# Attention in class order, and the last stage's first tiles brought in before attention has ended

## What was changed

Three numbers are now kept for every place in the class order, as bytes: the sample's slot in stage A's output, its slot in the class order, and the sample itself. They are computed at the start by seven further VectorE instructions and one more matrix product. Stage B takes its samples in this order: x, the modulation rows, the bias, and the masks are addressed by the unpacked bytes. The masks, fetched in stage A, go by one transfer for each sample instead of two for each four. The strengths' divisors (`modden`) are permuted by a matrix product and computed on VectorE instead of GpSimd.

At the end of stage B, SyncE loads the first three tiles of stage C ahead of its last two stores, TensorE turns the first of them before its last step of B, and ScalarE and VectorE split it there. The marks that let stage C's first gelu and first residual go on come when all stores of B have landed.

```diff
+        def ranked(eng, which, i):
+            words = rank_bytes[:, :, :].rearrange("p w b -> p (w b)").bitcast(I32)
+            word = eng.value_load(words[0:1, bass.ds(i + which * NQ, 1)])
+            limit = (QS + A_SLOTS - 1, C_SLOTS - 1, B - 1)[which]
+            return [nc.s_assert_within(eng.compute_val((word >> (8 * q)) & 255), 0, limit,
+                                       skip_runtime_bounds_check_because="each byte is a slot or a sample's number")
+                    for q in range(QS)]
...
@@ stage A, SyncE: piece_in(g)
-                sp.wait_ge(s["mask_in"], g * 32)
-                for b2 in range(2):
-                    sp.dma_start(mask8[b2 * S:(b2 + 1) * S, bass.ds(n * PAIRS, PAIRS), :],
-                                 inp["mask_Bx1xSxS_bk0"][bass.ds(n * QS, QS)].rearrange("(a b) o q k -> b q (a o) k", b=2)[b2])\
+                sp.wait_ge(s["mask_in"], g * (16 * QS))
+                for j, b in enumerate(ranked(sp, 2, n)):
+                    sp.dma_start(mask8[(j % 2) * S:(j % 2 + 1) * S, bass.ds(n * PAIRS + j // 2, 1), :],
+                                 inp["mask_Bx1xSxS_bk0"][bass.ds(b, 1)].rearrange("a o q k -> q (a o) k"))\
                         .then_inc(s["mask_in"], 16)
...
@@ stage B, SyncE
+                    of = ranked(sp, 2, i + 1)
                     sp.wait_ge(s["b_added"], 2 * i + 2)
-                    load_bias(sp, i + 1)
+                    load_bias(sp, of)
...
-                    src = slots(sp, slot_i, 0, (i + 2) * QS, A_SLOTS - 1)
+                    src = ranked(sp, 0, i + 2)
...
-            for i in range(NQ - 2, NQ + 3):
+            for i in range(NQ - 2, NQ + 1):
                 b_step(i)
-            sp.wait_ge(s["b_out"], NQ * (16 * QS))
+            sp.wait_ge(s["b_pv"], 2 * NQ)
+            sp.wait_ge(s["b_out"], (NQ - 3) * (16 * QS))
+            for g in range(LEAD):
+                if g:
+                    sp.wait_ge(s["c_x_in"], g * 16)
+                sp.dma_start(x_ring[:, g, :].rearrange("p (a d) -> p a d", a=PAIRS),
+                             l2_out[g * QS:(g + 1) * QS].rearrange("(a b) s d -> (b s) a d", b=2))\
+                    .then_inc(s["c_x_in"], 16)
+            b_step(NQ + 1)
+            b_step(NQ + 2)
...
@@ TensorE, end of stage B
-            for i in range(NQ - 1, NQ + 3):
-                b_step(i)
+            for i in range(NQ - 1, NQ + 2):
+                b_step(i)
+            c_turn(0)
+            b_step(NQ + 2)
...
@@ ScalarE, start of stage C
+            c_xhi(0)
             act.activation(warm[:, 1:2], k("freq"), ACT.Gelu)
             act.sem_inc(s["c_gelu"], 1)
-            c_xhi(0)
+            act.wait_ge(s["b_out"], (LEAD + 1) * (16 * QS))
...
@@ VectorE, start of stage C
-            dve.wait_ge(s["c_x_in"], 16)
             dve.memset(zeros[:, :, :], 0.0).then_inc(s["c_blank"], 1)
-            for t in (hid_h, hid_l):
-                dve.memset(t[:, last2, :].bitcast(F32), 0.0).then_inc(s["c_blank"], 1)
-            dve.memset(yout[:, :, :], 0.0).then_inc(s["c_centred"], 1)
-            dve.wait_ge(s["c_blank"], 3)
+            c_xlo(0)
+            b_step(NQ + 2)
+            dve.wait_ge(s["b_out"], NQ * (16 * QS))
+            dve.wait_ge(s["c_blank"], 1)
+            dve.sem_inc(s["c_centred"], 1)
             dve.sem_inc(s["c_split"], 1)
             dve.sem_inc(s["c_res"], 1)
-            c_xlo(0)
```

More of the change, by code:

```diff
@@ L176, in build @@
         dst_bytes = sb("dst_bytes", [1, C_TILES + 2, QS], U8)
-        slot_i = sb("slot_i", [1, 2, B], I32)
+        rank_bytes = sb("rank_bytes", [1, 3, B], U8)
+        rank = sb("rank", [P, 1])
+        cum = sb("cum", [P, E])
+        safe_in = sb("safe_in", [P, 1])
         piece_i = sb("piece_i", [1, 1, A_TILES + 1], I32)
@@ L282, in build @@
         last_f = yout[0:1, :, :].rearrange("p a d -> p (a d)")[:, E * (A_TILES + 1):(E + 1) * (A_TILES + 1)]
+        in_order = hflat[:, 1536:1536 + B]
+        lower = hflat[:, 1664:1664 + E * E].rearrange("p (e f) -> p e f", e=E)
         srow = hflat[0:1, 1024:1024 + A_SLOTS]
@@ L389, in load_quad, with load_bias, load_ada @@
                               of[bass.ds(n, 1)].rearrange("a s d -> (a s) d")).then_inc(sem_in, 16)
-        def load_bias(eng, i):
-            for p in range(PAIRS):
-                for b2 in range(2):
[L394 to L403, removed]
+        def load_bias(eng, of):
+            for j, n in enumerate(of):
+                eng.dma_start(bias[(j % 2) * S:(j % 2 + 1) * S, j // 2, :].rearrange("q (h k) -> q h k", h=NH),
+                              inp["fside_Bx16xSxS_0"][bass.ds(n, 1)].rearrange("a h q k -> q (a h) k"))\
+                    .then_inc(s["b_bias_in"], 16)
+        def load_ada(eng, of):
+            for j, n in enumerate(of):
+                eng.dma_start(ada[(j % 2) * S:(j % 2 + 1) * S, j // 2, :],
+                              emb_dram[bass.ds(n, 1), :].to_broadcast([S, 2 * D])).then_inc(s["b_ada_in"], 16)
         def bounds(eng, which, e):
@@ L438, in _ @@
             sp.dma_start(gw1_in, inp["L2_cond_gate_w1"]).then_inc(s["small_in"], 16)
-            sp.dma_start(safety, inp["condB_safetyscore"].partition_broadcast(P)).then_inc(s["small_in"], 16)
+            sp.dma_start(safe_in[:, :], inp["condB_safetyscore"].rearrange("(b o) -> b o", o=1)).then_inc(s["small_in"], 16)
             sp.dma_start(gw2_t[:, :], inp["L2_cond_gate_w2"].rearrange("o n -> n o")).then_inc(s["small_in"], 16)
@@ L513, in _ @@
             a_store(n_a)
-            first = slots(sp, slot_i, 0, 0, A_SLOTS - 1, 2)
+            first = ranked(sp, 0, 0)[0:2]
             sp.wait_ge(s["a_out"], apart(sp, (n_a + 1) * 16))
             sp.wait_ge(s["a_x_in"], apart(sp, (n_a + 2) * (16 * QS)))
-            load_quad(sp, [n + QS for n in first], l0_out, s["b_x_in"])
+            load_quad(sp, first, l0_out, s["b_x_in"])
             sp.wait_ge(s["emb_out"], 16)
@@ L526, in b_load_x @@
                     sp.wait_ge(s["b_norm"], i)
-                load_quad(sp, [n + QS for n in src], l0_out, s["b_x_in"])
+                load_quad(sp, src, l0_out, s["b_x_in"])
             def b_load_w(i):
@@ L537, in b_load_ada @@
                     sp.wait_ge(s["b_xm"], i)
-                load_ada(sp, i)
+                load_ada(sp, ranked(sp, 2, i))
             def b_store(i, dst):
@@ L555, in b_step @@
                 if among(i, -3):
-                    dst = slots(sp, slot_i, 1, (i - 3) * QS, C_SLOTS - 1)
+                    dst = ranked(sp, 1, i - 3)
                     b_store(i - 3, dst)
@@ L581, in c_store @@
                 store_quad(dst, ring(y_ring, (j + 1) % 4), out, sem_out)
[L583 to L588, removed]
             n_c = total(sp, 1)
@@ L615, in _ @@
                     .then_inc(s["routed_ps"], 1)
+            pe.wait_ge(s["routed"], 4)
             for which in range(2):
-                last = pe.matmul(ps[0:1, 6, which * B:(which + 1) * B], slot_of[:, which:which + 1], ident,
-                                 start=True, stop=True)
-            last.then_inc(s["routed_ps"], 1)
+                pe.matmul(ps[0:1, 6, which * B:(which + 1) * B], slot_of[:, which:which + 1], in_order,
+                          start=True, stop=True)
+            pe.matmul(ps[0:1, 6, 2 * B:3 * B], k("sample"), in_order, start=True, stop=True).then_inc(s["routed_ps"], 1)
             pe.wait_ge(s["cols_here"], 16)
@@ L667, in _ @@
             pe.wait_ge(s["turned"], 4)
+            pe.wait_ge(s["setup_act"], 2)
+            pe.matmul(ps[:, 5, 0:B], safety, in_order, start=True, stop=True).then_inc(s["routed_ps"], 1)
             for c in range(4):
@@ L889, in b_step @@
                     b_fc2(i - 1, 0)
-            pe.wait_ge(s["setup_act"], 3)
+            pe.wait_ge(s["setup_act"], 4)
             pe.wait_ge(s["ada_w_in"], 32)
@@ L925, in _ @@
                 b_step(i)
-            for i in range(NQ - 1, NQ + 3):
-                b_step(i)
-            pe.wait_ge(s["c_w_lo"], NQ)
             def c_turn(g):
@@ L934, in c_turn @@
                 turn(xin, xT).then_inc(s["c_xT"], 1)
+            for i in range(NQ - 1, NQ + 2):
+                b_step(i)
+            c_turn(0)
+            b_step(NQ + 2)
+            pe.wait_ge(s["c_w_lo"], NQ)
             def c_first(c, g):
@@ L970, in _ @@
             pe.wait_ge(s["c_out_rows"], 3)
-            c_turn(0)
             for c in range(len(FIRST)):
@@ L1015, in _ @@
             act.activation(uvt, ps[0:2 * R, 4, 0:D], ACT.Copy).then_inc(s["turned"], 1)
-            act.activation(safety, safety, ACT.Exp, scale=-1.0).then_inc(s["setup_act"], 1)
+            act.activation(safe_in[:, :], safe_in[:, :], ACT.Exp, scale=-1.0).then_inc(s["setup_act"], 1)
+            act.wait_ge(s["setup_act"], 1)
+            act.activation(safety, safe_in[:, :].to_broadcast([P, P]), ACT.Copy).then_inc(s["setup_act"], 1)
             act.activation(warm[:, 0:1], k("freq"), ACT.Gelu)
@@ L1071, in _ @@
```

(35 more changed lines are left out.)

## The program it belongs to

```python
x = L0(x, expert[b])        # one of 8 experts: 256 -> 1024 gelu -> 256, residual, layer norm
x = L1(x, mask, bias, t)    # modulated layer norm, 16-head attention, 256 -> 1024 -> 256
x = L2(x, safety[b])        # x + strength[b] * response(x), low-rank, gated
out = {0: nr, 1: tsr, 2: sr}.get(condition[b], zeros)(x)   # 2, 2 or 3 dense layers, gelu
x = layer_norm(x + out) * gamma + beta
```

## The kernel as it stood

| | |
|---|---|
| time, median of 3 runs | 1681.51 us (1681.46 to 1684.53) |
| the profiled execution: time, span | 1681.8 us, 1679.9 us |
| mean granted TensorE clock | 0.965 |
| TensorE matmul busy | 1548.1 us, 92% of the span |
| VectorE, ScalarE, GpSimd busy | 1213.2, 981.4, 928.2 us |
| x tile loads of stage A, issue to landing (median) | 2.1 us for 64 KB |
| TensorE's share of the chain that ended last | 74% |

### Its profile

One profiled execution on the slowest core, in us unless ns is written; L12 is line 12 of the kernel. 1 busy time (PEld: TensorE's weight loads), 2 busy tenths in 40 slices (PEclk: granted clock), 3 DMA queues, 4 the chain that ended last, 5 costly groups with the idle time before them and its releaser, 6 DMA issues.

```text
span 1679.9 us, 48104 instructions
## 1 busy us (share of the span) xinstructions
PE 1548.1 (92%) x15353; PEld 1477.7 (88%) x15354; DVE 1213.2 (72%) x2614; ACT 981.4 (58%) x1891; POOL 928.2 (55%) x853
## 2 busy tenths in 40 slices
PE   5999999999986799999999999999999999689995
PEld 4998998898875799999999999999999998688994
DVE  5677777767774778787878787878777777279764
ACT  3555655655542566656665657566666665356663
POOL 6466556646645565656565646465656563057533
PEclk8999999999995999999999999999999999799998
DMA  7232132133125343434352424343434340134322
GB/s 269 89 97 86 58 96 96 46 102 95 43 61 109 61 82 66 88 63 91 59 96 58 97 58 93 63 89 67 85 70 83 72 79 15 26 106 125 94 62 62
DMA packets 241783, 136.74 MB, mean 81 GB/s; under 512 B 158143, under 2 KB 230361, under 8 KB 241241
## 3 DMA queue, kind: packets, MB, share of 16 engines
q1 hardware_dynamic: 226409, 123.17, 31.9%
q10 hardware_dynamic: 15344, 13.20, 2.9%
HBM read 107.21 MB, written 29.10 MB: 81 GB/s over the span
## 4 chain that ended last, share of the span: by engine, by line
PE 74%; DVE 10%; issue 6%; ACT 3%; SPq 1%; POOL 1%; DMA 1%; ACTq 1%; DVEq 1%; POOLq 0%
PE ps L358 21%; PE ps L360 18%; PE ps L359 18%; PE ps L773 5%; PE ps L638 5%; DVE ht_h L1616 3%; PE ps L747 3%; PE ps L761 2%; DVE hid_l L1296 1%; DVE ht_l L1296 1%; ACT ps L1214 1%; PE ps L827 1%; DVE hid_h L1381 1%; PE ps L820 1%; PE ps L693 1%
## 5 line engine op out<-in xcount | busy, mean ns | idle before, releaser
L1296 DVE TENSOR_TENSOR hid_l<-hid,hid_h 128x512 fp32r<-128x512 f32 x264 | 193.0, 734 | 118.4 <-ACT hid_h L1143 82.1
L358 PE MATMUL ps<-wc_hi,hid_h 128*128 128x256 f32 (+1 forms) x680 | 204.0, 300 | 21.8 <-DVE hid_l L1296 21.8
L358 PE MATMUL ps<-xh,wc_hi 128*128 128x256 f32 x720 | 207.5, 288 | 15.3 <-DVE xl L1296 9.1
L1790 POOL TENSOR_TENSOR rstd<-vare,minus_half 128x2 f32<-128x2 f32 x99 | 81.0, 818 | 228.6 <-DVE vare L1398 228.6
L360 PE MATMUL ps<-xh,wc_lo 128*128 128x256 f32 x720 | 204.2, 284 | 0.0
L359 PE MATMUL ps<-xl,wc_hi 128*128 128x256 f32 x720 | 204.2, 284 | 0.0
L359 PE MATMUL ps<-wc_lo,hid_h 128*128 128x256 f32 (+1 forms) x680 | 196.4, 289 | 0.0
L360 PE MATMUL ps<-wc_hi,hid_l 128*128 128x256 f32 (+1 forms) x680 | 196.2, 289 | 0.0
L1043 ACT ACTIVATE hid<-ps,cols 128x256 f32<-128x256 f32 x272 | 114.1, 471 | 136.4 <-PE ps L360 136.4
L1939 POOL TENSOR_TENSOR stage<-stage,amax 128x1024 f32<-128x1024 f32 x64 | 122.1, 1908 | 110.0 <-DVE amax L1578 110.0
L1917 POOL TENSOR_TENSOR stage<-stage,maskf 128x1024 f32<-128x1024 f32 x64 | 165.5, 2606 | 7.0 <-DMA stage<-fside_Bx16xSxS 7.0
(11 more groups left out here) (288 smaller groups left out, 5103.9 us busy)
## 6 DMA issues: line engine op xcount, KB each, us to landing
stage<-fside_Bx16xSxS SPq DMA_DIRECT2D x124, 256.0 KB, 5.0
ada<-emb_dram SPq DMA_DIRECT2D x124, 128.0 KB, 2.8
xin<-x SPq DMA_DIRECT2D x144, 64.0 KB, 2.1
out<-stage SPq DMA_DIRECT2D x144, 64.0 KB, 2.0
l_out<-yout SPq DMA_DIRECT2D x35, 256.0 KB, 2.2
shared<-l_out ACTq DMA_DIRECT2D x34, 256.0 KB, 2.9
l_out<-yout SPq DMA_DIRECT2D x128, 64.0 KB, 2.0
xin<-l_out SPq DMA_DIRECT2D x126, 64.0 KB, 2.1
```

The costliest lines, as they stand in the source:

```text
L358: pe.matmul(o, lhs[0], rhs[0], start=first, stop=False)
L1296: return dve.tensor_tensor(out_t, whole, high.bitcast(F32), ALU.subtract)
L1790: pool.tensor_tensor(to[:, :], of[:, :], minus_half[:, :], ALU.pow).then_inc(sem_rstd, 1)
```

## Measured

The edit hardly moved the run time (+0.44%).

The changed kernel takes 1689.62 us (median of 5 runs, 1688.7 to 1691.73), the kernel before 1681.58 us (5 runs). The ratio is 1.0044, with a 95% interval of 1.0029 to 1.0059: slower by 0.4%. The profiled execution took 1688.79 us and has a span of 1687.0 us, 7.1 us more than before.

A forecast was written before the change was run, and what follows sets the result against it. TensorE was taken to set the pace, waiting at the seam between attention and the last stage. Terms: 1681.5 - 9.3 (seam) + 17 (expert-stage stalls) + 1 (start) = 1690; predicted 1689 us, range 1674 to 1701.

The forecast's parts named there:

- The gain at the seam: Between attention and last stage: with the first tile ready, the first gelu waits for the stores alone, about 9.3 us less.
- The delay of the x load: SyncE's queue, expert stage: four mask transfers about 2.4 us, unpacking about 1.1 us, so x comes about 1.9 us later.
- From delay to stall: Expert stage: half a microsecond spare, TensorE stands about 1.4 us at about every second tile, 11 to 15 stalls, say 17 us.
- the absorbed idle time: Expert stage: weight changes, with their own wait, absorb some of the stalls; no separate size given.
- The start: Start of the kernel: the longer routing adds about 1 us.

## Afterwards

### Why the prediction was right

**The forecast held: 1689 us was said, 1689.62 us was measured.** The change bought a shorter seam at the end of attention and paid for it with a longer queue in the expert stage, and the second was the larger. The two sides were forecast by their right mechanisms; that the number came within 1 us is in part luck, as the terms below show.

**The main cause of the slowdown** is that the mask transfers and the reading of their addresses stand ahead of the next tile's x load in SyncE's one queue. The x load came 1.95 us later after the tile's store (6.57 instead of 4.62 us), TensorE, which had not waited for x at all, waited for it 17 times and 14.8 us, and stage A grew by 14.0 us. With the same transfers moved behind the x load, the ratio to the kernel before fell from 1.0044 to 0.9969; with two transfers and no unpacking it was 0.9950.

**The gain at the seam** was forecast as 9.3 us, the time from the landing of attention's stores to the first gelu of the last stage. From attention's last turn of probabilities to that gelu the trace has 64.2 us before and 55.4 us after, 8.8 us less. With this part alone put back it was 64.9 us, and the kernel went from 1.0044 to 1.0109 of the time before. The turn and the split that were put into attention's drain did not lengthen it: from the last turn of probabilities to attention's last matmul it took 49.3 us before, 49.7 after and 49.9 with them taken out again.

**The delay of the x load** was forecast as 1.9 us: four transfers at x's own pace, and one more unpacking at the gap that another unpacking left in the queue. It was 1.95 us, but the two parts were off in opposite directions: the transfers cost 1.1 us where 0.85 was said (2.64 instead of 1.55), the unpacking 0.87 where 1.1 was said (a gap of 1.17 instead of 0.30).

**From delay to stall.** Said: half a microsecond is spare, so TensorE stands 1.4 us at about every second tile, 11 to 15 times, and the steps in which the expert's weights change absorb some of it; 15 to 21 us, say 17. The mechanism held. A stalled step from one tile's turn (the four matmuls that read x) to the next took 13.82 instead of 12.50 us, 1.3 us more, so about 0.6 us were spare. In places the turns follow each other after 13.82, then 12.55, then 13.82 us, because a late turn makes its tile longer and gives the next load time; elsewhere, as from 227 to 280 us, every step took 13.1 to 13.3 us. The 17 waits were 0.9 us in the mean and 1.6 at most. Stage A came to 14.0 instead of 17 us more: this is the term that was mis-sized.

**What the forecast did not have is TensorE's granted clock,** the share of its full 2.4 GHz that it is given. From the second turn of stage A on, the steps without a weight change gained 20.9 us, and the seven with one gave back 8.8. Only 3.7 of these are the absorbed idle time that was forecast. The other 5.1 us are clock: in the kernel before, TensorE works through the tiles without a gap, stands 2.4 us in a weight change, and in six of the seven the clock falls to half behind that, so that it is busy for 14.5 us in the step; in the kernel after, with its waits for x, this happens in two of the seven, and in the others it is busy for 13.1 to 13.2 us. The mean granted clock agrees in every run that has one on record: 0.963 to 0.967 before, 0.968 to 0.971 after. Without these 5.1 us stage A would have grown by about 19 us, an estimate (14.0 + 5.1): still within the 15 to 21 that were said, but more than the 17. What keeps the clock up was not tested. The traces without a wait for x in stage A have six and seven falls, the one with 3 waits has five, those with 11 to 17 waits have two or three; whether the waits themselves or only the shifted times do it stays open.

**The start** was put at 1 us. With the longer routing SyncE issues the first weight piece at 33.94 instead of 32.81 us, 1.1 us later. The first turn of stage A came 1.48 us later, but this number does not count: the second turn waits for its x load in either kernel, and came 3.3 us later (43.65 instead of 40.32), which is those 1.1 us and some 2.2 us of unpacking and masks ahead of that load.

The sum then reads -8.8 for the seam, +3.3 up to the second turn of stage A, +12.2 from there to its last turn and +0.4 for the rest = 7.1 us in the profiles, and 1681.58 to 1689.62 in the times. The prediction's sum was -9.3 + 17 + 1 = +8.7.

### What to carry to other kernels

Before anything is added to a queue that issues transfers in order, find the load behind it that an engine will wait for, and work out from the trace how much earlier it lands than it is needed: here that was 0.6 us, and 1.95 us were added. Transfers that nobody waits for soon, such as masks for a later stage, go behind the load that is needed next.

Two additions that seem to cost little alone (1.9 us for the unpacking and 2.8 us for the two further transfers, over 33 steps of stage A against the kernel before) can cost 12.2 us together. Before that is put down to slack, compare the granted clock step by step: here TensorE was busy for 4.9 to 5.1 us less in the weight changes in each of the three cases, a gain that is had once and not twice.

### What the runs showed of the hardware

On SyncE's queue the number of transfers counted, not their bytes: four masks of 4 KB took 2.64 us to issue, four x parts of 64 KB 2.45 us, two masks of 8 KB 1.55 us. The Trainium skill says on its page "DMA: Bandwidth & Descriptors", under "Rules for kernel authors", that to spread transfers over issuing engines only saves the issue time of a sequencer. Here that issue time, with the unpacking, is what the tiles waited for; no run here moved transfers to another engine.

One read of four packed numbers with its shifts and masks held SyncE for 0.87 to 0.93 us before the first transfer that used them. The same page, under "Latency and other measured facts", gives a floor of about 600 ns for what it calls `tensor_load`. Whether the read here is one, no run shows; the trace has the read and the unpacking together and does not go below that floor.

The same weight change kept TensorE busy for 14.46 us at a mean granted clock of 0.90 and for 13.22 us at 1.00; at the lower one the clock stood at 0.50 for a part of the step, behind a wait of 2.39 us that both had.
